# Attention with exponentials taken keys-as-rows from a second score product, in place of transposed exponentials

## What was changed

The exponentials are no longer taken from the scores that gave the maxima. The first score product stays (two banks in place of three), for the maxima alone. Once for each group of four heads the negated maxima are split into a high and a low part, transposed on TensorE, copied to SBUF by ScalarE and moved by two DMAs into two spare rows of the queries (rows 112 and 113), against which the keys hold ones. A second product, with keys as rows (three chunks of up to 128 keys x 256 queries for a head), then gives score minus maximum directly; six banks of 512 columns a group go through one ACTIVATE each, which writes pT. The transposes of the exponentials, their copies and the accumulated denominators go away. A value column of ones gives the denominators; two small products a group bring them to queries as rows, VectorE inverts them, GpSimd spreads them, TensorE transposes them back, all of it for each group of four heads. Every group has a fixed table of steps, up to 25 after its first; 18 steps follow the last batch's 32.

```diff
-            nmx = s("nmx", [P, TB * H1])
-            pD = s("pD", [P, AHEAD, NK1])
-            den = s("den", [P, NG1, HG1, TB])
-            rec = s("rec", [P, NG1, HG1, TB])
-            recX = s("recX", [P, TB, HG1, P // HG1])
+            v1 = s("v1", [P, 2, 3, NG1, 2, HPV, 2, DH1])
+            halves = s("halves", [P, 2])
+            rec = s("rec", [P, TB, HPV])
+            recX = s("recX", [P, TB, HPV, P // HPV])
+            nmx = s("nmx", [P, 2, TB, HPV])
+            hl = s("hl", [P, 2, TB, XROWS, HPV], F32R)
+            nmT = s("nmT", [XROWS * HPV, SEQ])
             attU = s("attU", [P, SEQ])
             attN = s("attN", [P, NG1, SEQ])
-            pT = s("pT", [P, PT_SLOTS, 3, SEQ])
+            pT = s("pT", [P, PT_SLOTS, 2, 3, SEQ])
...
+        SCORE_BANKS = 2
+        TURN_AT, LAND_AT, MOVE_AT = 6, 7, 8
+        BANK_AT = (10, 11, 12, 14, 15, 16)
+        VALUES_AT, AWAY_AT, DEN_AT, SPREAD_AT, RETURN_AT, ATT_AT = 18, 19, 21, 22, 24, 25
+        SPLIT_AT = 5
+        TAIL = (GROUPS - 1) * TB * HPV + ATT_AT + 1 - STEPS
+        ATT_STEPS = 3
...
+            def spread_rec(b, gi):
+                pool.wait_ge(d_den, second_of(group(b, gi) + 1))
+                after(pool, d_rx, second_of(group(b, gi)))
                 pool.sem_inc(pool_turn, 1)
-                pool.tensor_copy(recX[:], rec[:, g, :, :].rearrange("p h t -> p t h").unsqueeze(3).broadcast_to([P, TB, HG1, P // HG1])).then_inc(d_rx, 1)
+                pool.tensor_copy(recX[:], rec[:].unsqueeze(3).broadcast_to([P, TB, HPV, P // HPV])).then_inc(d_rx, 1)
...
-            def d_softmax(b, k):
-                act.wait_ge(d_mx, STEPS * b + k + 1)
-                after(act, d_pt, STEPS * b + last_in_bank(k) + 1)
-                act.activation(pD[:, k % AHEAD, :], ps[:, score_bank(k), 0:NK1], ACT.Exp, bias=nmx[:, k:k + 1],
-                               accum_out=den[:, k // TB // HG1, head_of(k) % HG1, k % TB:k % TB + 1]).then_inc(d_exp, 1)
-            def d_copy_pT(b, k):
-                h, t = k // TB, k % TB
-                act.wait_ge(d_pt, STEPS * b + k + 1)
-                after(act, d_pv, H1 * b + pT_before(h) + 1)
-                act.copy(pT[:, PT_SLOT[h], :, t * P:(t + 1) * P], ps[:, 5 + k % 2, 0:3 * P].rearrange("p (c n) -> p c n", c=3)).then_inc(d_eva, 1)
-            def d_copy_group(b, g):
-                act.wait_ge(d_pv, H1 * b + HG1 * (g + 1))
-                after(act, d_att, NG1 * b + g)
+            def d_land(b, gi):
+                act.wait_ge(d_nm, first_of(group(b, gi) + 1))
+                after(act, d_nd, 16 * XROWS * group(b, gi))
+                act.copy(nmT[:], ps[0:XROWS * HPV, 4, SEQ:2 * SEQ]).then_inc(d_nm, 1)
+            def d_move(b, gi):
+                act.wait_ge(d_nm, second_of(group(b, gi) + 1))
+                for m in range(XROWS):
+                    act.dma_start(qP[DKEY + m:DKEY + m + 1, 2 * gi:2 * gi + 2, :, :].rearrange("p a e n -> p (a e) n").bitcast(F32), nmT[m * HPV:(m + 1) * HPV, :]).then_inc(d_nd, 16)
+            def d_exps(b, gi, i):
+                act.wait_ge(d_pt, EXPS * b + BANKS * gi + i + 1)
+                after(act, d_pv, H1 * b + HPV * (gi if i >= 3 else gi - 1))
+                act.activation(pT_bank(gi, i), ps[:, 5 + i % 3, :], ACT.Exp).then_inc(d_exp, 1)
+            def d_away(b, gi):
+                act.wait_ge(d_pv, H1 * b + HPV * (gi + 1))
+                after(act, d_att, away_done(b, gi - 1) if gi else ATT_STEPS * NG1 * b)
                 act.copy(attU[:], ps[:, 4, 0:SEQ]).then_inc(d_au, 1)
...
+                for i, at in enumerate(BANK_AT):
+                    if n := group_at(b, k, at):
+                        d_exps(*n, i)
+                if n := group_at(b, k, AWAY_AT):
+                    d_away(*n)
...
-                after(pe, d_exp, STEPS * b + last_in_bank(k) + 1)
-                mm(ps[:, score_bank(k), 0:NKP], qP[:, h // 2, h % 2, t * P:(t + 1) * P], kM[:, s, h // 2, :], True, True).then_inc(d_s, 1)
+                after(pe, d_mx, STEPS * b + k - SCORE_BANKS + 1)
+                mm(ps[:, k % SCORE_BANKS, 0:NKP], qP[0:DKEY, h // 2, h % 2, t * P:(t + 1) * P], kM[0:DKEY, s, h // 2, :], True, True).then_inc(d_s, 1)
             KEYS_AT = (0, NKEY, NKEY + P)
-            def d_transpose(b, k):
-                pe.wait_ge(d_exp, STEPS * b + k + 1)
-                after(pe, d_eva if k % 2 else d_evd, H1 * b + k // 2)
-                for c, at in enumerate(KEYS_AT):
-                    last = pe.transpose(ps[:, 5 + k % 2, c * P:(c + 1) * P], pD[:, k % AHEAD, at:at + P], ident[:])
+            def d_turn_max(b, gi):
+                pe.wait_ge(d_hl, 2 * group(b, gi) + 2)
+                after(pe, d_nm, second_of(group(b, gi)))
+                after(pe, d_au, group(b, gi) - 1)
+                for t in range(TB):
+                    last = pe.transpose(ps[0:XROWS * HPV, 4, SEQ + t * P:SEQ + (t + 1) * P], hl[:, gi % 2, t, :, :].rearrange("p x q -> p (x q)").bitcast(F32), ident[:])
+                last.then_inc(d_nm, 1)
+            def d_across(b, gi, i, s):
+                if i == 0:
+                    pe.wait_ge(d_nd, 16 * XROWS * (group(b, gi) + 1))
+                after(pe, d_exp, EXPS * b + BANKS * gi + i - 2)
+                for half in range(2):
+                    h, c = HPV * gi + (2 * i + half) // 3, (2 * i + half) % 3
+                    last = mm(ps[:, 5 + i % 3, half * SEQ:(half + 1) * SEQ], kM[:, s, h // 2, KEYS_AT[c]:KEYS_AT[c] + P], qP[:, h // 2, h % 2, :], True, True)
                 last.then_inc(d_pt, 1)
...
+            def d_values(b, gi, s, i):
+                if gi == 0:
+                    pe.wait_ge(d_cv[s], 64 * (i + 1))
+                pe.wait_ge(d_exp, EXPS * b + BANKS * (gi + 1))
+                after(pe, d_au, group(b, gi))
+                after(pe, d_nm, second_of(min(group(b, gi) + 2, GROUPS * BATCH) if isinstance(b, int) else group(b, gi) + 2))
                 for c, rows in enumerate((NKEY, P, P)):
-                    for n in range(h0, h0 + HPV):
-                        h = ORDER[n]
-                        at = 32 * (h // 2 % HQ)
-                        last = mm(ps[at:at + 32, 4, 0:SEQ], v1[0:rows, s, c, h // 2, 2 * (h % 2):2 * (h % 2) + 2, :].rearrange("p a d -> p (a d)"), pT[0:rows, PT_SLOT[n], c, :],
-                                  c == 0 and h % 2 == 0, c == 2 and h % 2 == 1, skip_group_check=True)
+                    for q in range(HPV):
+                        last = mm(ps[32 * q:32 * (q + 1), 4, 0:SEQ], v1[0:rows, s, c, gi // 2, gi % 2, q, :, :].rearrange("p a d -> p (a d)"),
+                                  pT[0:rows, pT_slot(gi, q // 2), q % 2, c, :], c == 0, c == 2, skip_group_check=True)
                         if c == 2:
                             last.then_inc(d_pv, 1)
-            def d_sums(b, g):
-                pe.wait_ge(d_rx, NG1 * b + g + 1)
-                after(pe, d_att, NG1 * b + g)
-                if g == E_SUMS and not (isinstance(b, int) and b == 0):
+            def d_dens(b, gi):
+                pe.wait_ge(d_au, group(b, gi) + 1)
+                after(pe, d_den, second_of(group(b, gi)))
+                if den_bank(b, gi) == HEAD_BANK:
+                    pe.wait_ge(f_low, LOW_CHOSEN)
+                else:
+                    pe.wait_ge(d_mx, STEPS * b + TB * HPV * gi + DEN_AT + AHEAD - 1)
+                ones_at = ident[:].rearrange("p (q e d) -> p q e d", q=HPV, e=2)
+                for t in range(TB):
+                    last = mm(ps[:, den_bank(b, gi), NKP + HPV * t:NKP + HPV * (t + 1)], attU[:, t * P:(t + 1) * P], ones_at[:, :, 1 - gi % 2, 0], True, True)
+                last.then_inc(d_den, 1)
+            def d_return(b, gi):
+                pe.wait_ge(d_rx, first_of(group(b, gi) + 1))
+                after(pe, d_att, att_read(b, gi - 1) if gi else ATT_STEPS * NG1 * b)
+                after(pe, d_x, TB * b)
+                if gi and not (isinstance(b, int) and b == 0):
                     pe.wait_ge(e_in, E_STEPS * b)
-                after(pe, d_x, TB * b)
                 for t in range(TB):
                     last = pe.transpose(ps[:, 3, t * P:(t + 1) * P], recX[:, t, :, :].rearrange("p h n -> p (h n)"), ident[:])
-                last.then_inc(d_den, 1)
+                last.then_inc(d_rx, 1)
...
+            def d_step(b, s, i, k):
+                if n := group_at(b, k, DEN_AT):
+                    d_dens(*n)
+                if n := at_step(b, k + AHEAD):
+                    d_scores(*n, s if k + AHEAD < STEPS else 1 - s)
+                if n := group_at(b, k, TURN_AT):
+                    d_turn_max(*n)
+                for bank, at in enumerate(BANK_AT):
+                    if n := group_at(b, k, at):
+                        d_across(*n, bank, s if n[0] is b else 1 - s)
+                if n := group_at(b, k, VALUES_AT):
+                    d_values(*n, s if n[0] is b else 1 - s, i if n[0] is b or s else i - 1)
+                if n := group_at(b, k, RETURN_AT):
+                    d_return(*n)
...
```

(171 more changed lines are left out.)

148 lines of the change are left out of this document (52 added, 96 removed).

## The computation

```python
qkv = (x @ w_qkv.T).reshape(B, N, 3, H, D).transpose(2, 0, 3, 1, 4)
q, k, v = (qkv[0], qkv[1], qkv[2])
k = jnp.concatenate([extra_k, k], axis=2)      # 77 context keys + 256
v = jnp.concatenate([extra_v, v], axis=2)
attn = jnp.einsum('bhnd,bhmd->bhnm', q * scale, k).astype(jnp.float32)
attn = jax.nn.softmax(attn, axis=-1).astype(dtype)
out = jnp.einsum('bhnm,bhmd->bhnd', attn, v)
out = out.transpose(0, 2, 1, 3).reshape(B, N, C)
return out @ w_proj.T + b_proj
```

## The kernel as it stood

| | us |
|---|---|
| median of three runs | 1431.69 (1425.82 to 1431.85) |
| the profiled execution | 1423.44 (span 1421.4) |
| PE busy over the span | 1294.6 (91%) |
| DVE busy | 830.3 (58%) |
| ACT busy | 707.2 (50%) |
| POOL busy | 522.1 (37%) |
| pT copies out of PSUM, first to last | 742.8 to 1101.0 |
| row gathers by GpSimd (yg), issue to landing | 2.8 |
| 512 KB loads by SyncE, issue to landing | 4.3 to 4.7 |

### One profiled run, no edit

One profiled execution on the slowest core, in us unless ns is written; L12 is line 12 of the kernel. 1 busy time (PEld: TensorE's weight loads), 2 busy tenths in 40 slices (PEclk: granted clock), 3 DMA queues, 4 the chain that ended last, 5 costly groups with the idle time before them and its releaser, 6 DMA issues. The chain is left out here.

```text
span 1421.4 us, 30343 instructions
## 1 busy us (share of the span) xinstructions
PE 1294.6 (91%) x8150; PEld 1039.7 (73%) x8152; DVE 830.3 (58%) x2162; ACT 707.2 (50%) x1862; POOL 522.1 (37%) x580
## 2 busy tenths in 40 slices
PE   5999989999999999999756888889987999999998
PEld 3887667777777777777545666767765889999997
DVE  7879834333333333333348687787777576666666
ACT  2444644444444444444234787877885444444443
POOL 1012443333333333332386667776641111110110
PEclk9999999999999999999967999999998999999999
DMA  4022226677576656743443221221210000000000
GB/s 111 0 91 78 61 59 201 203 219 223 163 209 178 193 160 201 218 121 108 123 128 86 63 72 57 64 66 54 73 64 9 16 16 16 15 15 8 7 8 15
DMA packets 105406, 134.03 MB, mean 94 GB/s; under 512 B 29587, under 2 KB 89331, under 8 KB 105299
## 3 DMA queue, kind: packets, MB, share of 16 engines
q1 hardware_dynamic: 62339, 59.05, 14.3%
q0 software_dynamic: 15456, 48.62, 12.7%
q10 hardware_dynamic: 27504, 25.05, 5.2%
HBM read 100.66 MB, written 32.01 MB: 93 GB/s over the span
## 5 line engine op out<-in xcount | busy, mean ns | idle before, releaser
L761 POOL DMA_INDIRECT xg<-n_rows,idx x191 | 181.0, 947 | 296.3 <-DVE wS L2185 228.0
L1283 PE MATMUL ps<-wgu,xT 128*128 x764 | 259.1, 462 | 0.3 <-ACT xT L1081 0.3
L1283 PE MATMUL ps<-wdn,hT 88*128 (+1 forms) x892 | 228.1, 381 | 4.8 <-ACT hT L1117 2.4
L1161 ACT ACTIVATE pD<-ps,nmx 128x333 f32<-128x333 f32 x256 | 139.2, 547 | 78.4 <-DVE nmx L2344 70.8
L2344 DVE TENSOR_REDUCE nmx<-ps 128x1 f32<-128x333 f32 x256 | 126.3, 497 | 83.2 <-PE ps L1283 82.2
L1283 PEld LDWEIGHTS ps<-wdn,hT 88*128 88x128 f32 x892 | 154.1, 190 | 23.4 <-issue 4.9
L1632 PE MATMUL ps<-ident,pD 128*128 128x128 f32 x768 | 134.0, 285 | 37.0 <-DVE pT L2350 34.8
L2188 DVE TENSOR_TENSOR hC<-sg,ps 128x176 f32<-128x176 f32 x191 | 64.5, 338 | 173.3 <-ACT sg L1091 172.7
L1283 PEld LDWEIGHTS ps<-wgu,xT 128*128 128x128 f32 x764 | 130.1, 190 | 41.6 <-issue 0.8
L2191 DVE COPY hT<-ps 88x256 f32<-88x256 f32 x191 | 80.3, 421 | 131.4 <-PE ps L1379 131.4
L1091 ACT ACTIVATE sg<-ps 128x176 f32<-128x176 f32 x191 | 60.6, 317 | 184.7 <-PE ps L1283 184.7
(11 more groups left out here) (314 smaller groups left out, 2963.4 us busy)
## 6 DMA issues: line engine op xcount, KB each, us to landing
y_rows<-yC ACTq DMA_DIRECT2D x191, 128.0 KB
wgu<-in_wgu SPq DMA_DIRECT2D x64, 352.0 KB
wdn<-in_wdn SPq DMA_DIRECT2D x64, 176.0 KB
xg<-n_rows,idx POOLq DMA_INDIRECT x191, 3.0
kraw<-in_kD SPq DMA_DIRECT2D x8, 308.0 KB
x<-in_x SPq DMA_DIRECT2D x4, 512.0 KB, 4.7
n_rows<-nB SPq DMA_DIRECT2D x4, 512.0 KB, 4.3
yg<-y_rows,slotG POOLq DMA_INDIRECT x128, 2.8
```

Of the source, the lines that this page charges most:

```text
L761: pool.indirect_dma_start(out=xg[:, b % XS, :], out_offset=None, in_=n1_rows, in_offset=bass.IndirectOffsetOnAxis(ap=idx[:, b:b + 1], axis ...
L1161: act.activation(pD[:, k % AHEAD, :], ps[:, score_bank(k), 0:NK1], ACT.Exp, bias=nmx[:, k:k + 1], accum_out=den[:, k // TB // HG1, head_of ...
L1283: return pe.matmul(o, lhsT, rhs, start=start, stop=stop, **kw)
```

## A guess before measuring

No engine was full; the score, maximum, exponential, transpose, copy loop, with PE waiting in order for pT copies, was the bound. Saving 46 us over eight batches and giving back about 12 at the ends led to 1398 us, between 1368 and 1430.

## On the chip

Run time went up by 7.7%.

The kernel became slower: 1537.07 us (median of ten runs, 1528.36 to 1544.34) against 1426.8 us for the kernel before, timed in the same rounds. The ratio is 1.0769, with a 95% interval of 1.0745 to 1.0794. The profiled execution has a span of 1538.1 us against 1421.4, and its mean granted TensorE clock is 0.939 against 0.974.

A forecast was written before the change was run, and what follows sets the result against it.

The forecast's parts named there:

- The exponentials as 128 x 512 blocks: On ScalarE, 24 new ACTIVATEs of 512 columns a batch, estimated at 0.6 us each, 14.4 us.
- TensorE's work: On PE, 32 transpose triples give way to 48 products and small turns and sums; falls 2 to 5 us a batch.
- ScalarE was to fall by nearly 18 us a batch: On ACT, 24.1 us of exponentials with reads and 16 copies go, 14.4 us of new ACTIVATEs come.
- VectorE by about 6: On DVE, 16 copies of 0.549 us, 8.8 us a batch, go; the net fall is about 6 us.
- The read of the sum: On ACT, 0.204 us counted with each of 32 removed exponentials of 0.548 us, together 24.1 us a batch.
- the new small work on both engines: Small additions on ScalarE and VectorE, not itemised; only net falls of nearly 18 and about 6 us a batch given.
- the loop is cut in two halves several steps apart, and most waits of PE should go: In the attention loop, separated halves should remove most PE waits; 38 us a batch expected, 5.8 less.
- The forecast gain of 46 us: In the attention batches, 5.8 us less for each, 46 us in eight.
- close to the limit: GpSimd, busy 28.7 of 40 us and with more spreads to do, would stand near its limit, about 33 us a batch.
- 12 us for both ends: Pipeline filling at the start and 18 steps at the end, partly filled by other products, give back about 12 us.
- The prediction's own way to a slower kernel: Maxima's DMA trip and spread behind GpSimd's gathers stop PE 1.5 us in 32 groups, 48 us, giving 1446 us; slower 0.15.

## Review

### Why the prediction was wrong

The prediction forecast 1398 us (1368 to 1430) and gave slower a chance of 0.15. The change made the kernel 110 us slower (1537.07 against 1426.8 us). The main cause that the runs show is that TensorE (PE), whose queue is in order, now waits for two trips through other engines, one new and one made twice as often: together they cost 50 to 56 us, and the larger one, a small copy held up in GpSimd's queue, 27 to 34.

**What was right.** The exponentials as 128 x 512 blocks take 0.597 us (0.6 was said).

**Terms that were mis-sized.** TensorE's work was to fall by 2 to 5 us a batch. With the spread of the reciprocals moved to ScalarE and the DMAs of the maxima left out, a batch takes 48.0 us (881.58 to 929.54 in that trace), of which 9.3 us are gaps in PE's timeline; before it took 43.4 us (863.10 to 906.47), with 4.1 us of gaps. That leaves 38.7 against 39.3 us of running, and some 3 us of the 38.7 were at the lower clock: it fell by 0.6 us as timed, some 2 us at an equal clock (an estimate from these figures). ScalarE was to fall by nearly 18 us a batch and VectorE by about 6. By the pages they fell by 9.8 (707.2 to 628.9 us in eight batches) and 2.6 (830.3 to 809.9). The read of the sum, 0.204 us, was added to each old exponential, though the two together follow each other every 0.53 us, as ScalarE's timeline before shows:

```profile
739.90 0.54 ACT L1161 ACTIVATE pD<-ps,nmx 128x333 f32<-128x333 f32 x1
740.34 0.19 ACT L1161 ACTIVATION_READ_ACCUMULATOR pD<-ps,nmx 128x1 f32 x1
740.43 0.53 ACT L1161 ACTIVATE pD<-ps,nmx 128x333 f32<-128x333 f32 x1
```

So 32 of them are worth 17 us and not 24.1. And the new small work on both engines (landings, splits, scalings, a second addition) was put too low: on VectorE at some 3 us of the 8.8 that its copies gave back, where the pages leave 6, and on ScalarE at next to nothing. This did not decide the sign, since neither engine was full.

**The step that failed** is "the loop is cut in two halves several steps apart, and most waits of PE should go". It took lighter engines for shorter waits. The waits grew instead: between the first and the last write of pT the gaps in PE's timeline add up to 49 us before and 119 us after. The forecast gain of 46 us was nearly all of those 49, so it left hardly any wait for the new pipeline. And the change put a new trip of the maxima (VectorE, TensorE, ScalarE, a DMA) ahead of PE's in-order queue and doubled the trip of the reciprocals (VectorE, GpSimd), each four times a batch, and both lead through places that are slow for reasons other than their load:

- *GpSimd's queue, the main single cause: 27 to 34 us.* The copy that spreads the reciprocals takes 0.40 us, but it stands behind the row sums (1.27, 1.27, 1.26 and 0.72 us) and the context copies of later batches. PE stopped for it 48.9 us in all, mostly some 5 us at a time. The same copy moved to ScalarE gave 1503.4 us in place of 1537.1, or 1.0577 of the kernel before in place of 1.0769. The prediction had seen GpSimd "close to the limit", from its busy time, 28.7 of 40 us. It isn't its limit that cost: it was busy 22.2 of 40 us. What counts is how long the work ahead of the urgent item is, with its own waits: at one stop the reciprocals were ready at 924.59, GpSimd was idle until 925.76 for a gather ahead in its queue, and the copy ran at 931.36. The Trainium skill, in "TensorE: Matmul & The Clock Gate", section "Architectural detail: the array is 16× 32×32, not 1× 128×128", calls the queue of each of GpSimd's cores strict FIFO; the trace agrees, with the spread at 931.36 right behind the row sum of 930.69.
- *The DMA of the maxima: some 22 us (13 to 32).* Two DMAs of 4 KB take 1.2 us to issue and PE gets on 2.5 us after the start of the issue; the table leaves two steps. With the spread on ScalarE and the DMAs taken out, the kernel took 1481.0 us against 1503.4. The Trainium skill, "DMA: Bandwidth & Descriptors", section "Anatomy of one DMA — SWDGE (gpsimd) path", gives about 2.0 us of fixed cost for a DMA issued by GpSimd; these were issued by ScalarE, another path, and their 2.5 us with the issue of both are near it.
- *The rest: 54 us over the kernel before (60 by the ratio, 1.0418), of which 51 show in the spans (1472.6 against 1421.4).* The start takes 14.6 us: the first group's eight maxima go through two banks with VectorE's row reductions (1.9 us each) between them, and only when all are in, turned and moved can the first exponential be taken, 757.4 us against a first copy of pT at 742.8. The end takes 7.7 us. The middle takes 28.9 us (387.1 against 358.2), in short waits for ScalarE's and VectorE's results; the gaps in PE's timeline there add up to 76 us against 49. The prediction had 12 us for both ends, and measured was 22.

The prediction's own way to a slower kernel was these two trips, at 1.5 us for each of 32 groups, 48 us. Together they measured 50 to 56 us, so its size was nearly right, but partly by luck: the spread did not wait a little in every group, it waited some 5 us at eight places and 8.8 at one, and behind row sums and context copies more than behind the gathers that were named. What was wrong beside it was to expect 46 us of gain. Even without both trips the middle is 28.9 us longer than before and not 46 shorter, and these 75 us are the largest part of the 139 us between forecast and result.

**Which of the short waits sets the pace is not settled.** Moving the projection units, the residuals and the turn of the maxima apart left the time where it was (1479.1 against 1481.0 us) and moved the waits to the two score banks, 14.1 us from 2.1. So no single one of the handoffs that were moved is the limit. That PE, VectorE and ScalarE go in lockstep, with two score banks, one projection bank and three for the exponentials, would fit this and is not shown. All eight banks of PSUM are taken, so a third score bank was not tried.

**The lower clock is not shown to be a second cause.** Behind a stop the granted clock is 0.50 to 0.52 (the 1.2 GHz level) for 3 to 5 us, and the stage's mean is 0.85 against 0.99. It looks like a cause of 110 us. But with the 5 us stops filled by idle transposes, the spread still on GpSimd and the clock full behind them, the kernel took 1535.8 us, the same: there the clock costs nothing. With the spread on ScalarE and the DMAs left out, a 1.8 us stop filled in each of six batches gave 1477.6 against 1481.0 us, and 1.0361 against 1.0418 of the kernel before. These intervals overlap, so up to some 10 us stay open, though five batches of the two traces take 242.8 us filled and 242.0 unfilled. The 1.1 us that PE gained right behind the stop were gone by the end of the batch; where they went isn't shown.

### What to carry to other kernels

Busy shares say what an engine could take on, not when it will answer. When a change routes something urgent through an engine, read from its timeline the longest run of work that can stand ahead of it: here 4.6 us ahead of a 0.40 us copy, on an engine that was busy 22 of 40 us. Count the trips between engines in front of an in-order queue before counting the work that is saved: 9.8 us less of ScalarE's time in a batch brought no gain, since no engine was full, and two trips a group cost 50 to 56 of the 110 us. Compare a forecast gain with the waits that are there to be saved: 46 us were nearly all of the 49. And a lower clock behind a stop is worth repairing only if the engine has no next wait to run into, as here it had while the spread was on GpSimd.

### What the runs showed of the hardware

- A cast of 128 x 8 elements on VectorE, SBUF to SBUF, takes 0.165 us in the median and, with the spread on ScalarE and the DMAs left out, 2.35 to 2.47 us at four places where GpSimd runs its SBUF additions back to back; one of 2.35 us ended within 0.04 us of a GpSimd addition. The maxima from PSUM stayed at 0.45 to 0.51 us throughout that trace. The Trainium skill, "SBUF — State Buffer", section "Terms", says that VectorE and GpSimd share a pair of SBUF ports, held for a whole instruction, and that the loser blocks; the 2.35 us agree with the blocking, though they lasted through two of GpSimd's instructions and not one. So a tiny operation on the critical path is not always tiny while GpSimd adds long rows.
- Behind 2.9 us in which PE was busy for 1.05, a stop of 1.85 us among them, the granted clock was 0.52 for the next 3.2 us. 24 products of 256 columns that take 1.50 us at the full clock took 2.79 us at the lower one (at 934.42 in the trace of the kernel after, where the granted clock was 0.50).
